# Context maxima one bank at a time, context scores one head of the pair at a time, and a newly merged plan

## The edit

The 104 max operations of the context become 208, "half_max", each of one bank and one head. The scores of a context tile become two operations, "scores1" and then "scores0", each with the two matmuls of one head; only the first of them waits for the slot. The semaphore "scored" now counts two for each tile, and exp waits for both. The self-attention keeps its operations. ORDER is merged anew over the finer operations. The number and shapes of the matmuls, reductions and exponentials are as before.

```diff
+HALVES = ("scores0", "scores1")
+HALVES_IN_TURN = ("scores1", "scores0")
...
-            yield from (("max", side, b, g * KT + n) for n in range(KT))
+            yield from (("half_max", side, b, 2 * KT * g + n) for n in range(2 * KT))
...
+        s=[("scores", *tile) for tile in tiles if tile[0] == "s"]
+        + [(name, *tile) for tile in tiles if tile[0] == "c" for name in HALVES_IN_TURN],
         m=list(maxima(groups)),
...
 ORDER = """
-auuuuuuuaavmdduuubvimmummkuuuttdkrsmsmxxuummssyxtmxkrstqkuduxmyxssdrsxmmuumyuuxyrm00t0m000sxm0mvsvti0mx0stxs0d
-vmxymmuumkmuumkxmsmksmtmxkysmmsmxuxeuqmmmyuumtyxmmss11uxmsuxmsumxxs1smmsupx0msmuxxxxumsxumms1smuumtsmmsuxdmxus
...
+auaavmummudummuuuubiuuttkrsxxxsmuumsrsmmmukruutxtddkrusxymsmuyxuxxmmsmdysmquummyuut00k0t00imvvv0d00smt0txs0kmm
...
+1msmuummspsmxx1ssummssumxxxxmss1umssmu1myssssmmx1uuuxmxsss1msxummvmmessssmmuummssmuxxxtmssssemmmuumxssmmussmms
+summssummuxxxxssmmuxyxmmsssmxxsuummmmsxxxsssxmmxxuussemmummssssmuummssumtmsssmxums1smumexxsmmyxexxumwxuxxxsxwx
...
 
-SLOT = numbered("scores", "hidden")
...
+            def half_scores(op):
+
+                name, side, b, u = op
+                hd = HALVES.index(name)
+                n = SLOT[op[1:]]
+                hg, kt = divmod(u, KT)
+                r = keys_in("c", kt)
+                if name == HALVES_IN_TURN[0]:
+                    if kt == 0:
+                        wait_out(pe, ("shift_rows", "c", b, hg))
+                    at_least(pe, exped, n - 1)
+                own = half_rows(hd)
+                for j in range(2):
+                    last = mm(slot_banks(n)[0:r, hd, j * S:(j + 1) * S], kx[b][own, 2 * hg + j, kt * P:kt * P + r],
+                              qx[b][own, 2 * hg + j, :], start=True, stop=True)
+                last.then_inc(scored, 1)
+
             def scores(op):
                 name, side, b, u = op
                 n = SLOT[op[1:]]
-                hg, kt = divmod(u, units(side) // HG)
-                r = keys_in(side, kt)
+                hg, kt = divmod(u, QT)
                 if kt == 0:
-
-                    if side == "s":
-                        for j in range(2):
-                            wait_out(pe, ("shift_rows2", side, b, hg), j)
-                    else:
-                        wait_out(pe, ("shift_rows", side, b, hg))
+                    for j in range(2):
+                        wait_out(pe, ("shift_rows2", side, b, hg), j)
                 at_least(pe, exped, n - 1)
                 if n < 2:
                     pe.wait_ge(rows_by_act, 2)
                     pe.wait_ge(rows_by_dve, 2)
                 dst = slot_banks(n)
-                kv = ks[b] if side == "s" else kx[b]
-                if side == "c":
-                    for j in range(2):
-                        for hd in range(2):
-                            own = half_rows(hd)
-                            last = mm(dst[0:r, hd, j * S:(j + 1) * S], kv[own, 2 * hg + j, kt * P:kt * P + r],
-                                      qx[b][own, 2 * hg + j, :], start=True, stop=True)
-                    last.then_inc(scored, 1)
-                    return
+                kv = ks[b]
 
                 w = S if kt == 0 else P
                 by_pair = [dst[:, hd, 0:2 * w].rearrange("p (j q) -> p j q", j=2) for hd in range(2)]
...
-                last.then_inc(scored, 1)
+                last.then_inc(scored, 2)
 
...
+            def half_maxima(op):
+
+                name, side, b, u = op
+                u, hd = divmod(u, 2)
+                g, i = divmod(u, KT)
+                if i == 0 and hd == 0:
                     pe.wait_ge(k_rows_in[b][g], 16 * 2 * len(RUNS))
                     wait_rows(pe, "c", b, g)
-                for hd in range(2):
-                    own = half_rows(hd)
-                    open_bank(pe, op, hd)
-                    if i < QT * 2 * CHUNKS:
-                        j, qt, c = i // (QT * CHUNKS), i // CHUNKS % QT, i % CHUNKS
-                        last = mm(bank(op, hd), qx[b][own, 2 * g + j, qt * P:(qt + 1) * P],
-                                  kx[b][own, 2 * g + j, c * BANK:(c + 1) * BANK], start=True, stop=True)
-                    else:
-
-                        for n in range(2 * QT):
-                            j, qt = divmod(n, QT)
-                            last = mm(bank(op, hd)[:, n * REST:(n + 1) * REST],
-                                      qx[b][own, 2 * g + j, qt * P:(qt + 1) * P],
-                                      kx[b][own, 2 * g + j, CHUNKS * BANK:SE], start=True, stop=True)
-                    last.then_inc(full(op, hd), 1)
+                own = half_rows(hd)
+                if i < QT * 2 * CHUNKS:
+                    j, qt, c = i // (QT * CHUNKS), i // CHUNKS % QT, i % CHUNKS
+                    last = mm(bank(op), qx[b][own, 2 * g + j, qt * P:(qt + 1) * P],
+                              kx[b][own, 2 * g + j, c * BANK:(c + 1) * BANK], start=True, stop=True)
+                else:
+
+                    for n in range(2 * QT):
+                        j, qt = divmod(n, QT)
+                        last = mm(bank(op)[:, n * REST:(n + 1) * REST], qx[b][own, 2 * g + j, qt * P:(qt + 1) * P],
+                                  kx[b][own, 2 * g + j, CHUNKS * BANK:SE], start=True, stop=True)
+                last.then_inc(full(op), 1)
...
+                if name != "max" and name in USES:
                     for j in range(USES[name]):
                         open_bank(pe, op, j)
                 if name == "warm":
...
-                    act.wait_ge(scored, k + 1)
+                    act.wait_ge(scored, 2 * (k + 1))
                     av(pt[k % PT][0:r, :, 0:w], slot_banks(n)[0:r, :, 0:w], ACT.Exp, scale=SCALE).then_inc(exped, 1)
                 elif name == "o_copy":
                     act.wait_ge(summed, SUMS[side, b, (i + 1) * (units(side) // HG) - 1] + 1)
...
-                elif name == "max":
+                elif name == "half_max":
+                    u, hd = divmod(i, 2)
+                    g, k = divmod(u, KT)
+                    n = b * HG + g
+                    if k == 0 and hd == 0 and n >= 2:
+
+                        dve.wait_ge(mx_made, shift_no(side, *divmod(n - 2, HG)) + 1)
+                    wait_full(dve, op)
+                    raw = m_raw[g % 2][:, hd * 16:(hd + 1) * 16]
+                    if k < 2 * QT * CHUNKS:
+                        c = k // CHUNKS * (CHUNKS + 1) + k % CHUNKS
+                        rmax(raw[:, c:c + 1], bank(op), AX.X).then_inc(emptied(op), 1)
+                    else:
+                        rmax(raw[:, CHUNKS:16:CHUNKS + 1],
+                             bank(op)[:, 0:2 * QT * REST].rearrange("p (a k) -> p a k", k=REST), AX.X
+                             ).then_inc(emptied(op), 1)
...
-                        for k in (KT - 2, KT - 1):
-                            for hd in range(2):
-                                wait_out(dve, ("max", "c", b, i * KT + k), hd)
+                        for k in range(2 * KT - WORK_BANKS, 2 * KT):
+                            wait_out(dve, ("half_max", "c", b, 2 * KT * i + k))

```

More of the change, by code:

```diff
@@ L138, in streams @@
         r=[(name, "s", 1, h) for h in range(HG // 2) for name in ("rows_k", "rows_q")],
-        s=[("scores", *tile) for tile in tiles],
+        s=[("scores", *tile) for tile in tiles if tile[0] == "s"]
+        + [(name, *tile) for tile in tiles if tile[0] == "c" for name in HALVES_IN_TURN],
         m=list(maxima(groups)),
@@ L160 @@
 ORDER = """
-auuuuuuuaavmdduuubvimmummkuuuttdkrsmsmxxuummssyxtmxkrstqkuduxmyxssdrsxmmuumyuuxyrm00t0m000sxm0mvsvti0mx0stxs0d
-vmxymmuumkmuumkxmsmksmtmxkysmmsmxuxeuqmmmyuumtyxmmss11uxmsuxmsumxxs1smmsupx0msmuxxxxumsxumms1smuumtsmmsuxdmxus
[L163 to L167, removed]
+auaavmummudummuuuubiuuttkrsxxxsmuumsrsmmmukruutxtddkrusxymsmuyxuxxmmsmdysmquummyuut00k0t00imvvv0d00smt0txs0kmm
+sxxmmvmsmmvmmmmkmmuummkmmsxmmmyskmmmuummmmxsmmxxdvmmmmuummyytsmemmxxmsssdmuumsssmmyxqumsxmsusmmxxsuum0muxmsmms
+ss1m1xmmmxsssmu1emsssxmmuummxtssmmmssmumsmsumummsumsmssxxxxyummss1umssmmuummxxxmxssdssmmmuumsssmmsxxumssmuxxts
+1msmuummspsmxx1ssummssumxxxxmss1umssmu1myssssmmx1uuuxmxsss1msxummvmmessssmmuummssmuxxxtmssssemmmuumxssmmussmms
+summssummuxxxxssmmuxyxmmsssmxxsuummmmsxxxsssxmmxxuussemmummssssmuummssumtmsssmxums1smumexxsmmyxexxumwxuxxxsxwx
+smmssummssumemssmummssmmssuumssmmsswuumssmmutussmsmmswuxxx22xssswwwwmmsuuumssssmmyx2umxxssmmu2sssmxxmsxxxuumss
+mmussmmuxmssmmssuuss22xmmt2uussmmssx2umwwssmmuss2mmumssssmmuuwmmssmxxxumssusswmmussmmssyuummssxxmmssxxuuxxxxxx
+ss22tssxuussxxuyxxss22xxuxx2ssssuussussus22sussuwxxssuss2xxu2ssussxussu22wuuw23y3h333whh33hhhh33333hhhhh3hhh33
+hhh3hhh33hh33hhhhh3hhhhhhoohhhhhhhhhhhhhohohhhhhhhhoooooo
 """
@@ L177 @@
 PLAN = make_plan()
-USES = dict(rows_q=2, rows_k=2, queries4=3, qk=2, v=1, k=1, val=1, max=2, shift_rows=1, shift_rows2=2, o_tok=1, o_t=1, proj=1, x_t=1, q=1, logit=1,
```

(56 more changed lines are left out.)

## What the kernel has to compute

```python
B, S, D, H, FF, E, K = (2, 256, 128, 16, 512, 8, 2)
HD = D // H
...
def _attn(q_in, k_in, v_in, wq, bq, wk, bk, wv, bv, wo, bo, causal):
    Q = (q_in @ wq + bq).reshape(Bq, Sq, H, HD)
    Kp = (k_in @ wk + bk).reshape(Bq, Sk, H, HD)
    V = (v_in @ wv + bv).reshape(Bq, Sk, H, HD)
    scores = jnp.einsum('bqhd,bkhd->bhqk', Q, Kp) / jnp.sqrt(jnp.float32(HD))
    ...
    a = jax.nn.softmax(scores, axis=-1)
    o = jnp.einsum('bhqk,bkhd->bqhd', a, V).reshape(Bq, Sq, Dm)
    return o @ wo + bo
...
x = _layernorm(x + _attn(x, x, x, ..., True), ln1_g, ln1_b)
x = _layernorm(x + _attn(x, ctx_1024, ctx_1024, ..., False), ln2_g, ln2_b)
x = _layernorm(x + _moe(x, ...), ln3_g, ln3_b)
```

## The kernel as it stood

| | before |
|---|---|
| time, median of 3 | 301.2 us (301.19 to 301.53) |
| the profiled execution | 300.83 us |
| its span on core 3, the slowest | 299.3 us |
| spans of the 8 cores | 295.6 to 299.3 us |
| TensorE busy | 266.1 us, 89% |
| VectorE busy | 226.2 us, 76% |
| ScalarE busy | 205.1 us, 69% |
| mean granted TensorE clock of core 3 | 0.959 |

### Profiler output for the unedited kernel

The page is one execution under the profiler, slowest core; times in us unless marked ns, Lnnn a source line. Parts: engine busy times, 40 slices in busy tenths (PEclk is TensorE's granted clock), DMA queues, the critical chain, the costliest instruction groups (busy, mean ns, idle before and its releaser), DMA issues.

```text
span 299.3 us, 8640 instructions; the slowest of 8 cores (295.6 to 299.3 us)
## 1 busy us (share of the span) xinstructions
PE 266.1 (89%) x2717; PEld 147.2 (49%) x2717; DVE 226.2 (76%) x471; ACT 205.1 (69%) x311; POOL 117.3 (39%) x192
## 2 busy tenths in 40 slices
PE   7779888888998999999899999999888889989980
PEld 4544446523243443433343334334323779979970
DVE  2776547587768899889899999888556676888873
ACT  3435864647146778788788968999998747967750
POOL 8035631339570103101001488485694273320322
PEclk9999999998559999999999999999999979999997
DMA  6912137005517940000000033222110000000001
GB/s 171 318 35 72 40 68 152 9 0 121 129 34 159 193 102 2 3 2 1 3 2 2 10 99 106 75 70 72 38 35 5 1 3 0 0 2 2 2 0 35
DMA packets 11626, 16.28 MB, mean 54 GB/s; under 512 B 2864, under 2 KB 6832, under 8 KB 11584
## 3 DMA queue, kind: packets, MB, share of 16 engines
q1 hardware_dynamic: 11440, 15.58, 20.5%
q10 hardware_dynamic: 144, 0.16, 0.2%
HBM read 13.01 MB, written 2.72 MB: 53 GB/s over the span
## 4 chain that ended last, share of the span: by engine, by line
PE 66%; DVE 11%; issue 11%; ACT 6%; POOL 2%; DVEq 1%; ACTq 0%; POOLq 0%
PE ps L593 18%; PE ps L631 12%; PE ps L546 9%; DVE m_raw_c L1078 3%; PE ps L655 3%; PE ps L648 2%; PE ps L712 2%; ACT pt L908 2%; PE ps L800 2%; PE ps L704 2%; PE ps L787 2%; PE ps L786 2%; PE ps L785 2%; PE ps L802 1%; PE ps L801 1%
## 5 line engine op out<-in xcount | busy, mean ns | idle before, releaser
L908 ACT ACTIVATE pt<-ps 128x1024 f32<-128x1024 f32 (+1 forms) x120 | 115.2, 997 | 27.5 <-PE ps L593 12.0
L1078 DVE TENSOR_REDUCE m_raw_c<-ps 128x1 f32<-128x512 f32 x192 | 121.1, 684 | 16.3 <-PE ps L631 13.8
L593 PE MATMUL ps<-pt,vc 128*9 128x256 f32 (+1 forms) x832 | 61.5, 384 | 0.4 <-ACT pt L908 0.2
L631 PE MATMUL ps<-kx,qx 64*128 64x512 bf16 x192 | 52.7, 397 | 5.4 <-DVE m_raw_c L1078 1.7
L546 PE MATMUL ps<-qx,kx 64*128 64x256 bf16 (+1 forms) x416 | 41.2, 274 | 2.4 <-ACT pt L908 1.6
L1308 POOL TENSOR_TENSOR m_top<-mx,one 128x8 bf16<-128x8 f32 x16 | 3.3, 208 | 83.1 <-DVE mx L1098 56.1
L631 PEld LDWEIGHTS ps<-kx,qx 64*128 64x128 bf16 x192 | 15.1, 94 | 39.7 <-issue 36.5
L838 ACT ACTIVATE ht<-ps,wc 128x256 f32<-128x256 f32 x64 | 25.7, 473 | 12.7 <-PE ps L787 12.7
L546 PEld LDWEIGHTS ps<-qx,kx 64*128 64x128 bf16 (+1 forms) x416 | 17.9, 95 | 21.5 <-issue 18.2
L593 PEld LDWEIGHTS ps<-pt,vc 128*9 128x9 f32 (+1 forms) x832 | 14.5, 89 | 23.8 <-issue 19.7
L1355 POOL TENSOR_TENSOR acc<-acc,scaled 128x256 f32<-128x256 f32 x14 | 10.7, 766 | 28.9 <-DVE scaled L1207 28.9
(11 more groups left out here) (182 smaller groups left out, 442.1 us busy)
## 6 DMA issues: line engine op xcount, KB each, us to landing
stage<-in_w SPq DMA_DIRECT2D x16, 256.0 KB, 2.8
kx<-ck_scr SPq DMA_DIRECT2D x16, 150.1 KB
ck_scr<-k_part SPq DMA_DIRECT2D x18, 128.0 KB, 3.0
kx<-ck_scr SPq DMA_DIRECT2D x16, 100.1 KB
ctx_t<-in_ctx SPq DMA_DIRECT2D x6, 256.0 KB, 6.8
kx<-ck_scr SPq DMA_DIRECT2D x16, 50.0 KB
rows<-in_rows SPq DMA_DIRECT2D x1, 512.0 KB, 7.2
sel<-in_sel SPq DMA_DIRECT2D x1, 384.0 KB, 4.4
```

The costliest lines, as they stand in the source:

```text
L593: last = mm(o_ps[32 * h:32 * h + VC, q0:S], v[0:r, kt, hg * HPG + h, :], p[0:r, hd, j * nq:(j + 1) * nq], start=(kt == 0), stop=(kt == per ...
L631: last = mm(bank(op, hd), qx[b][own, 2 * g + j, qt * P:(qt + 1) * P], kx[b][own, 2 * g + j, c * BANK:(c + 1) * BANK], start=True, stop=True)
L908: av(pt[k % PT][0:r, :, 0:w], slot_banks(n)[0:r, :, 0:w], ACT.Exp, scale=SCALE).then_inc(exped, 1)
L1078: rmax(raw[:, c:c + 1], bank(op, hd), AX.X).then_inc(emptied(op, hd), 1)
```

## Timing with the edit

New time over old: 0.9846, so faster.

| | before | after |
|---|---|---|
| time, median | 301.19 us (298.62 to 301.53, 4 runs) | 296.5 us (294.56 to 297.86, 4 runs) |
| ratio after to before, 95% interval | | 0.9846 (0.9802 to 0.9891) |
| profiled execution | 300.83 us | 296.04 us |
| its span, slowest core | 299.3 us, core 3 | 294.5 us, core 4 |
| spans of its 8 cores | 295.6 to 299.3 us | 292.1 to 294.5 us |

What follows compares the result with a forecast made beforehand. In context attention VectorE and TensorE were both close to full, neither simply the limit; 301.2 us minus 6 for waiting given back plus 3 for lost score overlap was put at about 298.5 us, range 290.5 to 306.5 us.

Steps and rivals of the forecast that it cites:

- The direction and the size: Whole kernel: 298.5 us, range 290.5 to 306.5; faster by over 0.2% with 0.52, within 0.2% 0.12, slower 0.36.
- both terms of the sum: Context attention: 6 us gained from less waiting for maxima, 3 us lost as scores run head by head.
- VectorE waits 13.8 us for maxima: Context attention: a third to a half of this wait, 5 to 7 us, goes, nearly all on the path.
- a hidden wait for a bank: Context maxima on TensorE: next pair took 0.36 us, 0.13 us more, read as its second matmul waiting for a bank.
- Scores head by head lose overlap: Context scores on TensorE: neighbours often share a row half, perhaps 0.03 us more per tile, times 104 tiles 3 us.
- the bad case: Context scores lose all overlap within a head: 0.1 us more per tile, 10 us; with 5 us gained, about 306 us.
- Self-attention and experts keep their work: Self-attention and experts: same work, nothing counted for them in the sum, although their order also moves.

## Afterwards

### Why the prediction was right, and why its reasons were not

**The main cause.** The time fell by 4.6 us (ratio 0.9846) because the newly merged list lets TensorE's clock fall less, and orders routing and experts better; not because finer maxima and scores shortened VectorE's wait. The slowest core of an execution went from 299.5 to 294.9 us, the fastest from 293.9 to 292.2. So about 2.9 us of the gain is what slow cores had lost against fast ones, and about 1.7 us is order that every core gets.

**The clock, about 2.9 us.** In the kernel before, TensorE idles 0.99 us at about 71 us, in the change from self-attention to context attention, and on six of eight cores the granted clock then goes from 1.00 to 0.50 (2.4 to 1.2 GHz) and stays there for 7 to 17 us; the slowest core reaches its first expert matmul at 231.4 us, where the two on which it stayed up do so at 227.7 and 227.9. In the changed kernel TensorE is busy for 1.69 us of the 2 us in which it was busy for 1.00, and the mean clock in 60 to 120 us is 0.97 or 1.00 on every core. With the changed kernel's list up to the last scores and the old order behind it, the clock stayed up likewise; the slowest core took 297.0 us and not 299.5, and the fastest 293.9 us as before. So the front part of the new list is worth 2.5 us to the slowest core and nothing to one whose clock stays up. That what TensorE does in this place brings the fall, and that the fall costs time, is shown on the old list: with 11 matmuls of zeros put there, at the two longest idle times, and no operation split or reordered, no core fell there, the lowest core clock went from 0.958 to 0.980, the slowest core from 299.5 to 297.4 us and the kernel from 301.05 to 298.92 us (ratio 0.9954, interval 0.9915 to 0.9993). The zeros left 0.78 of the 0.99 us idle and pushed what followed 0.55 us later, so what exactly about this place brings the fall stays open. The Trainium skill (TensorE: Matmul & The Clock Gate, What's actually happening) says that the clock has two levels, that idleness takes it to the lower one, and that the monitor runs on its own time and is not reset with the kernel. This trace agrees on the two levels, 0.50 and 1.00, and the falls here stand behind idle time, though TensorE was still busy for 1.00 of the 2 us that hold it. No run here tests the third; it would fit that the same 0.99 us of idle time was followed by a fall on cores 1 and 3 and by none on core 6.

**The order of routing and experts, about 1.7 us.** On a core whose clock stayed up from 225 to 285 us, the time from the last reduction to the end went from 87.2 us (core 1 before) to 85.2 us (core 3 after). Giving the changed kernel the old order in this part alone made it 298.53 us, 2.0 us slower, its fastest core 293.9 us, as before, and its slowest 297.0 us. Giving the old list the new order made it only 1.5 us faster by the medians, 299.54 against 301.06 us, because there TensorE waits 1.43 us for the routing weights of the first batch element, which the new list has ready. In the old order, by contrast, TensorE transposed these weights at 230.8 us, after the first expert matmuls, and waited 0.44 us for them to come back and later 0.49 us for VectorE. The kernel before on core 6:

```profile
230.83 0.38 PE L765 MATMUL ps<-ident,r_comb 128*16 128x128 f32 x2
...
233.07 0.47 PE L773 MATMUL ps<-comb_t,pick 16*128 16x256 f32 x2 [0.44 <-DVE comb_t L1179]
...
238.71 0.42 PE L800 MATMUL ps<-h_hi,w_lo 128*128 128x256 f32 x1 [0.49 <-DVE acc L1207]
```

The changed kernel on core 3:

```profile
225.73 0.39 PE L778 MATMUL ps<-ident,r_comb 128*16 128x128 f32 x2
...
231.91 0.50 PE L786 MATMUL ps<-comb_t,pick 16*128 16x256 f32 x2
...
236.93 0.36 PE L813 MATMUL ps<-h_hi,w_lo 128*128 128x256 f32 x1
```

On six cores of before the clock also fell once more, between about 239 and 248 us, for 3 to 4 us; neither wait and no such fall is in the changed kernel, whose clock stayed at 1.00 from 225 to 285 us on all cores. What that fall cost is part of the 2.9 us above. How the 1.7 us divides among the waits was not measured.

Point by point:

- *The direction and the size: faster, 298.5 us, range 290.5 to 306.5.* The measured 296.5 us lies inside, and faster was the likelier side. The number is good by luck: both terms of the sum were of work that did not move the time. (The sum itself, 301.2 - 6 + 3, is 298.2 and not 298.5; nothing hangs on it.)
- *VectorE waits 13.8 us for maxima; a third to a half of it, 5 to 7 us, goes, as TensorE can do half of the scores while VectorE frees a bank.* This step failed. The wait is 13.1 us after; on cores whose clock stayed up in 60 to 120 us it is 11.0 us before and 10.6 to 11.9 us after. From the first to the last reduction such a core takes 146.6 us before and 145.5 us after, and it starts 1 to 2 us later. I read 0.13 us between two matmuls as a hidden wait for a bank and let it stand for the whole stage; with the old list and split operations, where nothing but the split is changed, the kernel took 301.55 us against 301.06.
- *Scores head by head lose overlap, 3 us, in the bad case 10 us.* This failed too, in both sizes. Four score matmuls hold TensorE 0.31 us in either order, and the old list with split operations has a ratio of 1.0005 (0.9965 to 1.0046). The Trainium skill (TensorEngine Tiling (Array Packing), Key Properties) says that different tiles of the array load and multiply in parallel; the trace agrees that neighbours on different row halves do multiply side by side, a single maximum and the scores behind it starting 0.13 us apart while the first lasts 0.37 us.
- *Self-attention and experts keep their work and I count nothing for them, although their order also moves.* This is the step that lost the true cause. Nearly all of the gain comes from there: the place where the clock came down stands in the change from self-attention to context attention, and the rest stands behind the last reduction.
- *The granted clock was not in the sum at all.* The page before showed it: two slices at 5 tenths of full speed at about 75 to 90 us, and cores of 0.959 to 0.986 with spans of 299.3 to 295.6 us. The slowest core was the one with the lowest clock. A list merged anew cannot keep an idle time of 0.99 us in its place except by chance.

**What stays open.** The old list with the zeros and the new end took 298.56 us and not 296.5. The 1.43 us for the routing weights explains the better part of that 2.1; behind it the clock fell on five of eight cores for 3 to 4 us, and the cores on which it did not still took 293.7 to 294.0 us; the rest was not taken apart. The new list leans on the split: with its halves joined by moving the first ones later it took 308.31 us, VectorE waiting 19.8 us for maxima, and the clock fell behind 76 us on six of eight cores. So the split may have a part in what keeps the clock up in the new list, and no run separates the two there; in the old list it changed neither time nor clock (301.55 us, lowest core clock 0.958). In the reduction stage the finer operations show 1.1 us at most. Whether a list for whole pairs could be merged that has the new front and end and reaches 296.5 us was not tried.

### What to carry to other kernels

When a list that orders several engines is merged anew, read the gain core by core and stage by stage before crediting the operation that was changed: here the changed stage gave next to nothing, and the places where the order moved as a side effect gave nearly all of it. Look first at the slowest core's clock; if it has stretches at half speed that other cores don't have, look at TensorE's idle time ahead of them, since with the kernel's time set by the slowest of eight cores a fall that may or may not come is a fall that nearly always comes somewhere. A few matmuls without purpose in that idle time are a cheap test of it.

### What the runs showed of the hardware

- Behind an idle time of 0.99 us, with shorter ones around it and TensorE at work otherwise, the clock fell to 1.2 GHz for 7 to 17 us on six cores, and not on the other two of the same execution.
- While the clock was down TensorE was nearly always busy (12.85 of 14 us) and the clock still did not rise for all that time; on core 2 it was back after 7 us, on core 3 after 17 us, at about 90 us.
- The order of four 64-row matmuls, alternating between row halves or two by two, made no difference: 0.31 us both ways.
- With the zeros in, the clock of four cores fell some 10 us later instead, behind a place where TensorE idled only 0.2 to 0.4 us three times.
